# Patch groups of 64 rows with even and odd columns, and every patch slot of the first steps filled

### Which function is being tuned?

```python
p = 16                                     # patches of 16 x 16 x 3 = 768 values
x = x.reshape(B, 14, p, 14, p, C).transpose(0, 1, 3, 2, 4, 5).reshape(B, 196, 768)
h = jnp.einsum('bnd,de->bne', x, W) + b
h = h + attn(layernorm(h))
h = h + ffn(layernorm(h))

def attn(x):
    z_star = softmax(jnp.einsum('bnc,ch->bhn', x, W_A), axis=-1)       # 12 heads
    roll = z_star[:, :, (pos[None, :] - pos[:, None]) % N] / N         # circular correlation
    out = jnp.einsum('bhij,bhjd->bhid', roll, V)                       # V = x W_V
    return out W_proj + b_proj

def ffn(X):                                # soft mixture: 8 experts of 4 slots
    Xn, sp = l2_normalize(X), l2_normalize(slot_params) * scale
    logits = jnp.einsum('bmd,dnp->bmnp', Xn, sp)
    D, C = softmax over tokens, softmax over slots
    Y = up(gelu(down(Xn gathered by D))) combined by C
```

### What was edited?

- A group is 64 patch rows, and a tile takes two neighbouring patch columns of it, the even one on partitions 0 to 63 and the odd one on 64 to 127. A group has 7 tiles and there are 14 groups; the 98 tiles stay, of the same size. The loads take whole image lines (2,688 B) where they took half lines.
- Within each half of an image the tokens lie with the even columns first; the tables of the transform follow that order, and the stores put the rows back. Each copy of rows into `h`, and each store, becomes two.
- 7 tiles instead of 14 come before `first_step`, which keeps ten; steps 0 to 10 have seven tiles each, and step 11 four. There are four buffers of `h_rows`.
- The transpose for slot 0 of a step stands near the end of the step before. The copies for quad s + 2 are issued in step s, and the loads follow them.
- The lower half of the weight split goes from VectorE to GpSimd. Step 11 has one `keep_warm`.

```diff
@@ -29,7 +29,7 @@
 QROWS = QI * GRID
-GROWS = 128
+GROWS = 64
 GROUPS = IMAGES * GRID // GROWS
@@ -39,17 +39,21 @@
 HT = GRID // 2
-TILES = GROUPS * GRID
-WIDE = HT * PIX
+TILES = GROUPS * HT
+WIDE = GRID * PIX
+ROWBUFS = 4
 LEAD = 3
-SKIP = {(4, 5), (5, 1), (5, 3), (5, 5), (6, 1), (6, 3), (6, 5)}
+FILL = 2 * HT + LEAD
+SKIP = set()
 LN_EPS, L2_EPS = 1e-5, 1e-6
...
-    j = np.arange(HALF)[:, None] + 0.5
+    order = np.arange(HALF).reshape(QTR, 2).transpose(1, 0).reshape(HALF)
+    j = order[:, None] + 0.5
     k_even, k_odd = 2 * np.arange(QTR), 2 * np.arange(QTR) + 1
@@ -60,10 +64,10 @@
     even_c, even_s = cos_sin(j, k_even[None], k_even[None])
-    even_s[:, 0] = (-1.0) ** np.arange(HALF)
+    even_s[:, 0] = (-1.0) ** order
     odd_c, odd_s = cos_sin(j, k_odd[None], k_odd[None])
     forward = np.stack([np.concatenate([even_c, even_s], 1), np.concatenate([odd_c, odd_s], 1)], 1)
-    t = np.arange(TOK)
+    t = np.concatenate([order, HALF + order])
     inv_c, inv_s = cos_sin(t[None] + 0.5, k[:, None], k[:, None])
@@ -134,8 +138,8 @@
-    out, n = {}, GRID + LEAD
-    for s in range(-1, QUADS + 2):
+    out, n = {}, FILL
+    for s in range(QUADS + 3):
         for t in range(HT):
@@ -161,12 +165,12 @@
-    return 16 * sum(len(PIECES[q][LAST[q]]) for q in range(quad + 1) if q % 3 == quad % 3)
+    return 32 * sum(len(PIECES[q][LAST[q]]) for q in range(quad + 1) if q % 3 == quad % 3)
...
-    return 16 * sum(len(PIECES[q][e]) for e, q in EARLY.items() if e <= g and e % 2 == g % 2)
+    return 32 * sum(len(PIECES[q][e]) for e, q in EARLY.items() if e <= g and e % ROWBUFS == g % ROWBUFS)
@@ -213,12 +217,12 @@
         x_raw = [sb(f"x_raw{i}", [128, SETS, RQ, WIDE]) for i in range(2)]
-        x_t = [sb(f"x_t{i}", [128, KQ, SETS, BLK]) for i in range(XT)]
-        h_rows = [sb(f"h_rows{i}", [128, GRID, DIM]) for i in range(2)]
+        x_t = [sb(f"x_t{i}", [128, KQ, 2 * SETS, BLK]) for i in range(XT)]
+        h_rows = [sb(f"h_rows{i}", [128, HT, DIM]) for i in range(ROWBUFS)]
         h = [sb(f"h{i}", [HALF, 2, QI, DIM]) for i in range(3)]
...
         h1 = h1_rows[0:HALF, :].rearrange("p (c b d) -> p c b d", c=2, b=2 * QI)
-        first_rows = h1_rows[:, 0:GRID * DIM].rearrange("p (j d) -> p j d", d=DIM)
+        x_lead = h1_rows[:, 0:SETS * RQ * LEAD * 2 * PIX].rearrange("p (u r w) -> p u r w", u=SETS, r=RQ)
         st = sb("st", [HALF, 2, QI, 6])
@@ -337,10 +341,10 @@
-        x_v = x.rearrange("b (i r) (s w) c -> s (b i) r (w c)", r=PATCH, s=2)
-        out_v = out.rearrange("(q b) (c p) d -> q c p b d", b=QI, p=HALF)
-        CHUNKS = ((0, 0, 3), (0, 3, HT), (1, 0, 3), (1, 3, HT))
+        x_v = x.rearrange("b (i r) w c -> (b i) r (w c)", r=PATCH)
+        out_v = out.rearrange("(q b) (c p s) d -> q c s p b d", b=QI, c=2, s=2)
+        CHUNKS = ((0, 0, 3), (0, 3, HT), (1, 0, 3), (1, 3, HT), (2, 0, LEAD))
         N_FIRST, N_CONST = 32, 64
@@ -348,76 +352,86 @@
+        def patches(g, u):
+            r0 = g * GROWS + u * BLK
+            return x_v[r0:r0 + BLK].rearrange("t (a r) w -> a t r w", a=4)
         def fetch_first(engine, chunk, sets):
-            s, a0, a1 = CHUNKS[chunk]
+            g, a0, a1 = CHUNKS[chunk]
+            dst = x_raw[g][:, :, :, a0 * 2 * PIX:a1 * 2 * PIX] if g < 2 else x_lead
             for u in sets:
-                part = x_v[s, u * BLK:u * BLK + BLK].rearrange("t (a r) w -> a t r w", a=4)
                 for a in range(4):
-                    engine.dma_start(x_raw[s][BLK * a:BLK * a + BLK, u, :, a0 * PIX:a1 * PIX],
-                                     part[a, :, :, a0 * PIX:a1 * PIX]).then_inc(s_x_first[chunk], 16)
+                    engine.dma_start(dst[BLK * a:BLK * a + BLK, u, :, :],
+                                     patches(g, u)[a, :, :, a0 * 2 * PIX:a1 * 2 * PIX]).then_inc(s_x_first[chunk], 16)
+        def load_x(engine, g, sets):
+            engine.wait_ge(s_turn, HT * (g - 1))
+            w0 = LEAD * 2 * PIX if g == 2 else 0
+            for u in sets:
+                for a in range(4):
+                    engine.dma_start(x_raw[g % 2][BLK * a:BLK * a + BLK, u, :, w0:WIDE],
+                                     patches(g, u)[a, :, :, w0:WIDE]).then_inc(s_x[g % 2], 16)
...
-            src = first_rows if g == 0 else h_rows[g % 2]
-            done = s_h[quad % 3] if g == LAST[quad] else s_he[g % 2]
+            done = s_h[quad % 3] if g == LAST[quad] else s_he[g % ROWBUFS]
             for i, c, at, r0, count in PIECES[quad][g]:
                 if c in halves_c:
-                    engine.dma_start(h[quad % 3][at * GRID:(at + count) * GRID, c, i, :],
-                                     src[r0:r0 + count, :, :]).then_inc(done, 16)
+                    for s in range(2):
+                        engine.dma_start(h[quad % 3][QTR * s + at * HT:QTR * s + (at + count) * HT, c, i, :],
+                                         h_rows[g % ROWBUFS][GROWS * s + r0:GROWS * s + r0 + count, :, :]
+                                         ).then_inc(done, 16)
+        split = ((w_v, w_v_parts), (w_p, w_p_parts))
         tiles = tiles_of_steps()
...
         def _(sp):
-            def load_x(half):
-                s, g = half % 2, half // 2
-                sp.wait_ge(s_turn, HT * (half - 1))
-                part = x_v[s, g * GROWS:(g + 1) * GROWS].rearrange("(u t) (a r) w -> u a t r w", u=SETS, a=4)
-                for u in range(SETS):
-                    for a in range(4):
-                        sp.dma_start(x_raw[s][BLK * a:BLK * a + BLK, u, :, :], part[u, a]).then_inc(s_x[s], 16)
             def move(quad, g):
-                sp.wait_ge(s_rows, GRID * (g + 1))
+                sp.wait_ge(s_rows, HT * (g + 1))
                 after(sp, s_h1, QI * (quad - 2))
...
                 at = quad % 2 * QI
-                sp.dma_start(out_v[quad, c], h1[:, c, at:at + QI, :]).then_inc(s_out[quad % 2], 16)
...
-            LOADS = {s: s + 5 for s in range(-1, 5)}
-            LOADS.update({s: s + 4 for s in range(6, 10)})
-            MOVES = {0: ((2, 1), (3, 1)), 1: ((4, 1),), 2: ((4, 2), (5, 2)), 3: ((6, 2),), 4: ((6, 3), (7, 3)),
-                     5: ((8, 3),), 6: ((9, 3),), 7: ((9, 4), (10, 4)), 8: ((11, 4),), 9: ((11, 5), (12, 5)),
-                     10: ((13, 5),), 11: ((13, 6), (14, 6)), 12: ((15, 6),)}
+                for s in range(2):
+                    sp.dma_start(out_v[quad, c, s],
+                                 h1[QTR * s:QTR * (s + 1), c, at:at + QI, :]).then_inc(s_out[quad % 2], 16)
...
+            LOADS = {0: 4, 1: 5, 2: 6, 3: 7, 4: 8, 5: 9, 6: 10, 7: 11, 8: 12, 9: 13}
...
                     store(s - 2, 1)
+                if 3 <= s + 2 < QUADS:
+                    for g in sorted(PIECES[s + 2]):
+                        move(s + 2, g)
                 if s in LOADS:
-                    load_x(LOADS[s])
-                for quad, g in MOVES.get(s, ()):
-                    move(quad, g)
-            for chunk in range(4):
-                fetch_first(sp, chunk, (0, 1))
-            load_x(2)
-            sp.wait_ge(s_rows, GRID)
+                    load_x(sp, LOADS[s], range(SETS))
+            fetch_first(sp, 0, (0,))
+            fetch_first(sp, 1, (0,))
+            fetch_first(sp, 2, (0,))
+            fetch_first(sp, 3, (0,))
+            fetch_first(sp, 4, (0,))
+            sp.wait_ge(s_rows, HT)
             move_h(sp, 0, 0, (0,))
-            load_x(3)
-            move_h(sp, 1, 0, (0,))
-            move_h(sp, 2, 0)
-            for s in range(-1, QUADS + 2):
+            load_x(sp, 2, (0,))
+            move(1, 0)
+            move(1, 1)
+            load_x(sp, 3, range(SETS))
+            move(2, 1)
+            move(2, 2)
+            for s in range(QUADS + 2):
                 step(s)
             for q in range(2):
-                sp.wait_ge(s_out[q], 32 * QUADS // 2)
+                sp.wait_ge(s_out[q], 64 * QUADS // 2)
@@ -492,10 +506,18 @@
             pool.wait_ge(s_zero, 1)
+            rstd(0)
+            for i in range(QI):
+                halves_sums(0, i)
+            spectra_low(0, 0)
+            pool.wait_ge(s_parts, len(split))
+            for w, (hi, lo) in split:
+                nc.gpsimd.tensor_tensor(lo[...], w, hi[...].bitcast(F32), ALU.subtract).then_inc(s_parts, 1)
+            spectra_low(0, 1)
             pool.wait_ge(s_ready, 2)
...
                                     ALU.pow).then_inc(s_ready, 1)
-            for s in range(-1, QUADS):
+            for s in range(QUADS):
                 step(s)
@@ -655,19 +677,21 @@
             act.dma_start(w_tok[:, :, :], w_tok_in).then_inc(s_embed, 16)
-            fetch_first(act, 0, (2, 3))
+            fetch_first(act, 0, (1,))
             act.dma_start(b_tok[:, :], tok_b.rearrange("(o e) -> o e", o=1).to_broadcast([128, DIM])).then_inc(s_embed, 16)
-            for chunk in range(1, 4):
-                fetch_first(act, chunk, (2, 3))
+            fetch_first(act, 1, (1,))
+            fetch_first(act, 2, (1,))
```

(141 more changed lines are left out.)

### Where does the old version spend its time?

The page is one execution under the profiler, slowest core; times in us unless marked ns, Lnnn a source line. Parts: engine busy times, 40 slices in busy tenths (PEclk is TensorE's granted clock), DMA queues, the critical chain, the costliest instruction groups (busy, mean ns, idle before and its releaser), DMA issues.

```text
span 667.9 us, 16665 instructions
## 1 busy us (share of the span) xinstructions
PE 621.5 (93%) x6220; PEld 577.4 (86%) x6220; DVE 481.2 (72%) x1391; ACT 356.3 (53%) x881; POOL 340.1 (51%) x361
## 2 busy tenths in 40 slices
PE   2977799999999999998999999999999999999985
PEld 2977798999999898998889998999989889898873
DVE  1646587778787777878787877878785778696733
ACT  0004153555656465666656564655656586775643
POOL 0007075546455564556554555645466567676420
PEclk9999999999999999899989999999999799999988
DMA  9979864533638273118237381742020303010111
GB/s 242 285 157 200 162 130 99 111 74 88 137 73 168 47 158 60 50 19 189 39 78 150 81 167 26 154 84 52 3 61 12 74 3 74 2 38 2 37 38 37
DMA packets 64059, 61.09 MB, mean 91 GB/s; under 512 B 5547, under 2 KB 63724, under 8 KB 63852
## 3 DMA queue, kind: packets, MB, share of 16 engines
q1 hardware_dynamic: 57874, 54.47, 38.0%
q10 hardware_dynamic: 6106, 5.57, 3.1%
HBM read 40.75 MB, written 9.63 MB: 75 GB/s over the span
## 4 chain that ended last, share of the span: by engine, by line
PE 69%; DVE 12%; issue 7%; POOL 7%; ACT 2%; DMA 2%; ACTq 1%; DVEq 0%; POOLq 0%
PE bank L986 64%; PE bank L1114 3%; POOL mix_t_lo L456 3%; DVE x_t L688 2%; DVE h_rows L847 2%; POOL sumdif L434 1%; POOL sumdif L435 1%; DVE sm L799 1%; DVE st L709 1%; DMA x_raw<-in_x 1%; DMA h<-h_rows 1%; DVE h_rows L701 1%; POOL u_spec L450 1%; ACTq L365 1%; POOL sm L426 0%
## 5 line engine op out<-in xcount | busy, mean ns | idle before, releaser
L986 PE MATMUL bank<-w_tok,x_t 128*128 128x192 f32 x1356 | 251.9, 338 | 33.0 <-DVE x_t L688 28.8
L986 PEld LDWEIGHTS bank<-w_tok,x_t 128*128 128x128 f32 x1356 | 226.3, 196 | 43.6 <-issue 22.4
L456 POOL TENSOR_TENSOR mix_t_lo<-mix,mix_t_hi 96x392 fp32r<-96x392 f32 x64 | 65.1, 1018 | 80.1 <-ACT mix_t_hi L559 80.0
L688 DVE STREAM_TRANSPOSE x_t<-x_raw 128x768 f32<-128x768 f32 x98 | 94.4, 966 | 12.9 <-DMA x_raw<-in_x 12.9
L450 POOL TENSOR_TENSOR u_spec<-v_own,v_cross 98x384 f32<-98x384 f32 x64 | 64.2, 1003 | 70.8 <-DVE v_cross L757 70.4
L511 ACT ACTIVATE xln<-h,sm 98x192 f32<-98x192 f32 x128 | 62.6, 540 | 36.8 <-DVE sm L735 36.8
L461 POOL TENSOR_TENSOR sm<-sm,halves 98x16 f32<-98x16 f32 x16 | 46.6, 2910 | 68.6 <-DVE sm L794 68.6
L701 DVE TENSOR_TENSOR h_rows<-bank,b_tok 128x192 f32<-128x192 f32 x98 | 34.2, 349 | 61.0 <-PE bank L986 61.0
L568 ACT ACTIVATE xn<-h_rows,sm 98x192 f32<-98x192 f32 x128 | 61.2, 541 | 28.6 <-DVE sm L804 28.6
L986 PE MATMUL bank<-w_p_hi,mix_t_hi 96*98 96x192 f32 (+1 forms) x256 | 70.4, 275 | 1.1 <-POOL mix_t_lo L456 0.7
L986 PE MATMUL bank<-w_v_hi,spec_hi 96*98 96x192 f32 x256 | 67.8, 265 | 0.4 <-DVE v_cross L757 0.3
(11 more groups left out here) (117 smaller groups left out, 1267.5 us busy)
## 6 DMA issues: line engine op xcount, KB each, us to landing
x_raw<-in_x SPq DMA_DIRECT2D x192, 168.0 KB, 5.7
out<-h_rows SPq DMA_DIRECT2D x32, 294.0 KB
h<-h_rows SPq DMA_DIRECT2D x114, 73.5 KB
x_raw<-in_x SPq DMA_DIRECT2D x16, 96.0 KB, 7.1
x_raw<-in_x ACTq DMA_DIRECT2D x16, 96.0 KB, 7.5
pack<-in_pack ACTq DMA_DIRECT2D x1, 1198.0 KB
x_raw<-in_x SPq DMA_DIRECT2D x16, 72.0 KB, 6.1
x_raw<-in_x ACTq DMA_DIRECT2D x16, 72.0 KB, 6.6
```

Of the source, the lines that this page charges most:

```text
L456: nc.gpsimd.tensor_tensor(lo[0:CH, :, :], mix[i % 2][:, :, :], hi[0:CH, :, :].bitcast(F32), ALU.subtract).then_inc(s_mix_lo, 1)
L688: nc.vector.transpose(x_t[n % XT][:, :, :, :].rearrange("p c u t -> p u c t"), x_raw[s][:, :, :, w * PIX:(w + 1) * PIX]).then_inc(s_turn, 1)
L986: return nc.tensor.matmul(dst, lhsT, rhs, start=start, stop=stop, **kw)
```

### What were the times without the change?

| | us |
|---|---|
| median of 3 runs | 667.17 (667.07 to 668.25) |
| time of the profiled execution | 669.73 |
| its span | 667.9 |
| TensorE busy | 621.5 (93%) |
| VectorE busy | 481.2 (72%) |
| ScalarE busy | 356.3 (53%) |
| GpSimd busy | 340.1 (51%) |

### What happened to the run time?

| | before | after |
|---|---|---|
| median | 667.12 us (664.18 to 668.25, 4 runs) | 658.33 us (656.89 to 659.56, 4 runs) |
| profiled execution, its span | 669.73 us, 667.9 us | 657.77 us, 656.0 us |

A forecast was written before the change was run, and what follows sets the result against it. A chain of tiles, copies, first norm and heads bounds the start until 78.85 us, then TensorE, busy almost throughout. 667.2 - 13 + 15 + 1 - 11 = about 659 us, range 650 to 667, faster 0.86.

The forecast's parts named there:

- The start, -13 us: Up to the first full step: seven fewer tiles, 13.7 us earlier; more copies give back 3, weight split returns about 2.
- Seven tiles into empty slots, +15 us: Steps 4 to 6: seven tiles moved from the start cost 2.2 us each on a TensorE without spare time, +15 us.
- The warming tile in step 11, +1 us: Step 11: one warming tile more adds 1 us.
- Waits and clock, -11 us: Step heads: earlier transpose removes most of 10.7 us of TensorE waits, and some of a tile's 3.87 instead of 2.22 returns.
- The danger named, copies that land too late for the steps 1 to 5: Steps 1 to 5: doubled copies from one queue land 4 us late, VectorE then TensorE stand, about 675 us; slower 0.10.

### Why the prediction came out at the right time, and which of its terms were mis-sized

The forecast was 659 us and 658.33 was measured, from 667.12 before. The main cause of the gain is one line of order: the transpose of the first patch tile of each step is now made at the end of the step before. With that alone, in the kernel before, the time was 654.41 us, ratio 0.9795 (0.9763 to 0.9828), 13 us less; with everything else and without it the time was 669.25 us, ratio 1.0021 (0.9994 to 1.0048) to before. The new groups of 64 rows, which start the first full step 13.4 us sooner, gave nothing by themselves, and with the order already changed they cost 3.9 us. Point by point:

- **The start, -13 us: right to the first full step, and then partly lost.** It opens at 65.3 us instead of 78.7. The terms inside the -13 were less exact than their sum. The seven tiles fewer gave 12.0 us, where 13.7 was counted. The copies of rows into the token layout, twice as many, took 13.1 us from the last row to the first statistics instead of 10.3, about the 3 us allowed for. From the statistics on 4.2 us more were gained, where 2 were counted. But the prediction let the gain end at that point, and step 0 then took 34.9 us instead of 31.3. There two things hold VectorE back: a small chain on VectorE and GpSimd that scales the slot parameters, and a load of x that is issued behind 18 copies, 14 of which wait for the rows of group 1. Moving the scaling alone changed nothing (VectorE's wait for the load grew from 1.8 to 3.4 us); moving the load ahead of those 14 copies as well made the step 33.0 us. What makes up the rest of the longer step 0 stays open.
- **Seven tiles into empty slots, +15 us: too large.** With the slots emptied again steps 4 to 6 took 101.8 us instead of 112.4, so the seven tiles cost 10.6 us, 1.5 each. The step that failed was to charge each its busy time, 2.2 us, on the ground that TensorE showed no spare time. In a step with four tiles it was idle for just 0.76 us, and yet the rest of that step, idle time included, took 1.9 us longer than beside seven tiles. Here TensorE was 98% busy by the profile (32.24 of 33.00 us) and still had room.
- **The warming tile in step 11, +1 us: right in size.** Such a tile is a group of products whose result nobody uses. Step 11 takes 34.6 us, and 33.2 with the order alone changed in the kernel before, which has no such tile there.
- **Waits and clock, -11 us: the right mechanism, and the size of it between two measurements.** Making the transpose earlier in the kernel before gave 13 us; making it late again in the kernel after took 10.9. In the kernel before the waits for the transpose were 10.7 us in 11 steps, and with the order changed they fell to none. The clock is the part that the prediction left nearly uncounted. In the profile of before it stood at half, 1.2 GHz, for 3.4 us after three of the four waits of 1.2 to 1.6 us, and for 6.8 us after a wait of 1.3 us in step 12. The clock and the engine's busy time around such a stretch of before (clock third from the right):

```profile
264.00:267.50 3.50, 1.98 (x23) 1.86 (x21) 3.43 (x7) 1.26 (x4) 3.47 (x4) 1.00 0.38 70
267.70:271.00 3.30, 3.30 (x11) 3.30 (x12) 2.64 (x8) 1.86 (x5) 0.99 (x1) 0.50 0.54 124
271.10:274.00 2.90, 2.90 (x34) 2.86 (x34) 2.44 (x12) 1.85 (x5) 0.66 (x1) 1.00 0.38 117
```

  The tile in this stretch, at the head of step 5, took 3.87 us. The tile at the head of step 6, behind a wait as long but with the clock whole, took 2.19:

```profile
302.59 2.19 PE L986 MATMUL bank<-w_tok,x_t 128*128 128x192 f32 x12 [1.58 <-DVE x_t L688]
```

  Step 5 took 35.0 us and step 6, with as many tiles, 33.8; steps 1 and 7, each with such a stretch, took 40.5 and 40.7 us instead of 38.3, of which 0.5 and 0.9 us were the longer wait. From these numbers I estimate 1.2 to 1.7 us for a stretch. With the transpose ahead the clock stayed whole through steps 1 to 11 in all six profiles. A fall does not follow every wait: with the transposes late again in the kernel after, 10 waits of 0.7 us and one of 1.2 us in steps 1 to 11 were followed by none, while in step 15 a wait of 0.74 us for GpSimd was followed by a fall in three of the profiles of all eight kernels, that of the kernel after among them.
- **The end: a term that the prediction did not have, +2.9 us.** From the last VectorE result to the end of the span it was 4.4 us before and is 7.2 us after. The doubled stores ran with the DMA engines 0.39 to 0.48 busy where the whole ones had reached 0.87 to 0.91, at the same engine time in all (2.2 us of each engine). Issuing half of them from a second queue left 6.9 us, so the time is in the transfers and not in the issuing.
- **The danger named, copies that land too late for the steps 1 to 5, did not come.** Steps 1 to 10 take 37.4 to 37.5 us each, all alike. Its price was also added up too low: five steps of 4 us on top of 659 are 679 us and not 675.

So the sum was right because its errors cancelled, and that they did so within 1 us is luck: 4 us too much for the tiles and up to 2 us too little for the order and the clock on the one side, 3.6 us in step 0 and 2.9 us at the end on the other.

On the end, the Trainium skill, "DMA: Bandwidth & Descriptors", in the section on why a DMA increments its semaphore by 16, says that a transfer runs on the largest number of engines up to 16 that divides the slowest dimension of both its sides. By that rule I estimate 14 engines for stores of 98 partitions and 7 for stores of 49, shares of 0.875 and 0.4375; the trace, with 0.87 to 0.91 and 0.39 to 0.48, lies near both, its highest readings a little above. No run here stored another number of partitions, so this reason for the lower share is not shown by experiment. The same page of the Trainium skill, under "Issuing engines are not separate DMA queues", says that a second issuing engine saves the time to issue and nothing else, and the 6.9 us with two queues agree.

### What carries over to other kernels?

Look first at what the bounding engine waits for at the same place in every step: a wait of 0.7 to 1.6 us in each of eleven steps, with the clock falling after three of the longer ones, was worth 11 to 13 us and was removed by moving one instruction per step, while a regrouping of all loads, copies and stores that shortened the start by 13.4 us ended at no gain by itself. When work is moved out of a start that waits into steps that are full, follow the gain to the end of the kernel before counting it. When transfers are split, look at the share of the DMA engines that each piece keeps busy, above all for the last store, which nothing hides.

### What did the runs show of the hardware?

- A store of 98 partitions kept the DMA engines 0.87 to 0.91 busy and moved 226 to 280 GB/s; two stores of 49 partitions in its place kept them 0.39 to 0.48 busy at 86 to 160 GB/s, whether one queue or two issued them; the engines' busy time in all stayed at 2.2 us.
- In the profile of before, single waits of TensorE of 1.2 to 1.6 us at the heads of full steps were followed by 3.4 us at half clock in three of four cases, and the seven waits of 0.7 us there by none; with the transpose late again in the kernel after, a wait of 1.2 us was not. A wait of 0.74 us in step 15 was followed by such a stretch in the profiles of three of the eight kernels.
- A step of 33.0 us in which TensorE was 32.2 us busy took three more tiles, 6.4 us of busy time, and became 4.5 us longer.
